# Earlier loads and a new order of items in a two-layer attention and mixture-of-experts kernel

## What was changed

It does four things. The first stacks of attention 1 get a place of their own at the top of SBUF; `combine_first` clears them head by head on GpSimd and loads them in step 9 of its 12 steps, and the attention no longer clears or loads them. The tile's row address in `experts_first` is read before the waits instead of after them. In `experts_second` four of the eight shared batches come before the experts and four after them, so that every count of items is shifted by `FIRST`. The weights of the first four experts are requested all at once, then the rows of the four, and the loop after that requests weights and rows of the same expert. A renewal of semaphores and the places of some tables in SBUF move as well.

```diff
 def combine_first(p, c, early):       # sync engine, step s of B + 4
+                if s == LOAD_STACKS:                                 # 9
+                    sp.wait_ge(q_rows_set, 2)
+                    sp.wait_ge(k_rows_set, 2)
+                    sp.wait_ge(kv.stored[0], 2 * kv.STORES)
+                    sp.wait_ge(q.stored[0], 2 * 32)
+                    for part in (0, 1):
+                        load_stacks(sp, c, 1, k_stack, q_stack, 0, part, stacks_loaded[part])
...
+                if s < H:                                            # GpSimd
+                    ins = nc.gpsimd.memset(q_stack[:, rows].bitcast(fp32), 0.0)
+                    ins = nc.gpsimd.memset(k_stack[:, rows].bitcast(fp32), 1.0)
 def attention(...):
-            for part in (0, 1):
+            for part in (() if early else (0, 1)):
                 load(0, 0, part)
-            for heads in (slice(0, HH), slice(HH, H)):
+            for heads in (() if early else (slice(0, HH), slice(HH, H))):
                 nc.vector.memset(KS[0][:, heads].bitcast(fp32), 1.0)
 def experts_first(p, c):
+                row = sp.value_load(ROW[0:1, bass.ds(j, 1)], min_val=0, max_val=E0 * N - P)
                 sp.wait_ge(x_turned, j + 1)
                 sp.wait_ge(row_made, j * 2 + 2)
-                row = sp.value_load(ROW[0:1, bass.ds(j, 1)], min_val=0, max_val=E0 * N - P)
 def experts_second(p, c, R, F):
+    FIRST = 4
-            in_steps(sp, E1, [(1, load_rows), (0, load_weights)], NB)
+            for u in range(NB):
+                load_weights(u, u)
+            for u in range(NB):
+                load_rows(u, u)
+            in_steps(sp, E1, [(0, behind_first(load_weights)), (0, behind_first(load_rows))], NB)
...
+            pe.wait_ge(F.shared_low, 1)
+            shared(0, FIRST)
             in_steps(pe, E1, [(0, turn), (1, up), (2, down)], NB)
-            in_steps(pe, B, [(0, up of shared batch b), (2, down of shared batch b)])
+            shared(E1 + FIRST, B - FIRST)
```

More of the change, by code:

```diff
@@ L516, in first_projections, with load_stacks, attention @@
     kv.psum.close()
-def attention(p, c, l, R, fill, F=None):
+def load_stacks(sp, c, l, k_stack, q_stack, b, part, loaded):
+    heads = slice(part * HM, (part + 1) * HM)
+    for name, buf, parts in (("kd", k_stack, (0, 1, 0)), ("qd", q_stack, (0, 0, 1))):
+        for row, hl in enumerate(parts):
+            src = c[f"{name}{l}"][hl, bass.ds(b, 1), part].rearrange("o (e h) t -> (o e) (h t)", h=HM)
+            sp.dma_start(buf[row * DH:(row + 1) * DH, heads].rearrange("e h t -> e (h t)").bitcast(fp32), src).then_inc(loaded, 16)
+def attention(p, c, l, R, fill, F=None, early=None):
     nc = p.nc
@@ L535, in attention @@
     start = p.top
-    KS, QS = zip(*[[p.sb(f"{n}_stack{l}{u}", [P, H, S], fp32r) for n in "kq"] for u in (0, 1)])
     V = [p.sb(f"v{l}{u}", [P, TB, H, HV], fp32) for u in (0, 1)]
@@ L550, in attention @@
     OT = p.sb(f"attn_t{l}", [P, KT, S], fp32)
+    below_stacks = p.top
+    KS, QS = [None, None], [None, None]
+    for u in (1, 0):
+        if u == 0 and early:
+            KS[0], QS[0] = early
+        else:
+            KS[u], QS[u] = (p.sb(f"{n}_stack{l}{u}", [P, H, S], fp32r) for n in "kq")
+    if fill:
+        p.top = below_stacks
+        tables_over_stacks(p, c)
     p.top = start
-    if fill:
-        tables_over_stacks(p, c)
-        p.top = start
     psum = ExitStack()
@@ L659, in load @@
                     sp.wait_ge(shifted, (b - 2) * H + (part + 1) * HH)
[L660 to L665, removed]
+                load_stacks(sp, c, l, KS[u], QS[u], b, part, loaded[u][part])
             def load_v(b, u):
@@ L1515, in tables_over_stacks @@
 def tables_over_stacks(p, c):
-    c["w2"] = p.sb("m0_w2", [P, E0, HT0, D], fp32)
+    pair = 2 * H * S * 4
+    second = p.top
     for n, w in (("b1", H0), ("b2", D)):
         c["m0_" + n] = p.sb(f"m0_{n}b", [P, E0, w], fp32)
-    c["above_tables"] = p.top
+    assert p.top <= second + pair
+    c["below_tables"], p.top = second, second + pair
+    c["w2"] = p.sb("m0_w2", [P, E0, HT0, D], fp32)
     c["tables_loaded"] = p.sem("m0_tables_loaded")
@@ L1617, in place_first @@
     psum.close()
-    p.top = c["above_tables"]
 def experts_first(p, c):
@@ L1644, in experts_first @@
     rs = p.sb("h_rstd", [P, NB], fp32)
+    assert p.top <= c["below_tables"]
     p.top = start
@@ L1813, in use_of, with combine_first @@
     return (j - u) // buffers
-def combine_first(p, c):
+def combine_first(p, c, early):
     nc = p.nc
@@ L1825, in combine_first @@
     AFTER_KV, AFTER_STATS, AFTER_Q = 2, 3, 8
+    LOAD_STACKS = 9
     yk = [p.sb(f"y_rows{n}", [P, K0, TB, D], fp32) for n in range(NB)]
@@ L1833, in combine_first @@
     kv, q = KeysAndValues(p, c, 1), Queries(p, c, 1)
+    k_stack, q_stack = early
+    assert p.top <= c["early_stacks"]
     p.top = start
+    q_rows_set, k_rows_set = p.sem("q_rows_set1"), p.sem("k_rows_set1")
+    stacks_loaded = [p.sem(f"kqv_loaded10{part}") for part in (0, 1)]
     loaded = p.sem("ln_loaded")
@@ L1892, in _ @@
                     nc.gpsimd.tensor_tensor(rs[:, u:u + 1], ve[:, u:u + 1], c["minus_half"][:, 0:1], ALU.pow).then_inc(rstd_done, 1)
+                if s < H:
+                    rows = slice(s, s + 1)
+                    last = s == H - 1
+                    ins = nc.gpsimd.memset(q_stack[:, rows].bitcast(fp32), 0.0)
+                    if last:
+                        ins.then_inc(q_rows_set, 2)
+                    ins = nc.gpsimd.memset(k_stack[:, rows].bitcast(fp32), 1.0)
+                    if last:
+                        ins.then_inc(k_rows_set, 2)
                 if s >= AFTER_STATS and (s - AFTER_STATS) % TB == 0:
@@ L2146, in load_weights, with behind_first @@
                         .then_inc(w_loaded[u], 16)
+            def behind_first(load):
+                return lambda e, u: None if isinstance(e, int) and e < NB else load(e, u)
             def load_rows(e, u):
@@ L2194, in add_rows @@
             def add_rows(e, u):
-                pool.wait_ge(F.y_copied, e + 1 + 2)
+                pool.wait_ge(F.y_copied, e + FIRST + 1 + 2)
                 pool.wait_ge(meta, (e + 1 + NB) * METAS)
@@ L2222, in turn @@
                 pe.wait_ge(x_loaded[u], use_of(e, u, NB) * 32 + 32)
-                pe.wait_ge(F.x_low, e + 1)
+                pe.wait_ge(F.x_low, e + FIRST + 1)
                 for k in range(KT):
@@ L2233, in up, with shared @@
                 pe.wait_ge(w23_low, e * 2 + 1 + 2 * NB)
-                F.up(pe, e, u % 2, lambda part: upw[part][u % 2], CAP)
+                F.up(pe, e + FIRST, u % 2, lambda part: upw[part][u % 2], CAP)
             def down(e, u):
                 pe.wait_ge(w23_low, e * 2 + 2 + 2 * NB)
-                F.down(pe, e, u % 2, lambda part: dnw[part][u], SLOT_TILES)
+                F.down(pe, e + FIRST, u % 2, lambda part: dnw[part][u], SLOT_TILES)
+            def shared(first, n):
+                for s in range(n + 2):
+                    if s < n:
+                        F.up(pe, first + s, s % 2, lambda part: F.shared_parts[part][:, 0:2], S)
+                    if s >= 2:
+                        F.down(pe, first + s - 2, s % 2, lambda part: F.shared_parts[part][:, 2], [(0, P), (P, P)])
+            pe.wait_ge(F.shared_low, 1)
+            shared(0, FIRST)
             in_steps(pe, E1, [(0, turn), (1, up), (2, down)], NB)
-            pe.wait_ge(F.shared_low, 1)
-            in_steps(pe, B, [(0, lambda b, u: F.up(pe, E1 + b, u, lambda part: F.shared_parts[part][:, 0:2], S)),
-                             (2, lambda b, u: F.down(pe, E1 + b, u, lambda part: F.shared_parts[part][:, 2], [(0, P), (P, P)]))])
+            shared(E1 + FIRST, B - FIRST)
         @block.scalar
@@ L2248, in high_slots @@
                 act.wait_ge(x_turned, e + 1 + NB)
-                F.high_x(act, e, u % 2, ps_x[:, :, 0:CAP], CAP)
+                F.high_x(act, e + FIRST, u % 2, ps_x[:, :, 0:CAP], CAP)
             def high_weights(e, u):
                 act.wait_ge(w_loaded[u], use_of(e, u, NB) * 48 + 48)
-                act.wait_ge(F.up_made, (e + 1) * HT1)
+                act.wait_ge(F.up_made, (e + FIRST + 1) * HT1)
                 nc.scalar.activation(upw[0][u % 2][:], w[u][:, 0:2], ACT.Copy).then_inc(w_high, 1)
-                act.wait_ge(F.down_made, e + 1)
+                act.wait_ge(F.down_made, e + FIRST + 1)
                 nc.scalar.activation(dnw[0][u][:], w[u][:, 2], ACT.Copy).then_inc(w_high, 1)
             def copy_y(e, u):
-                act.wait_ge(F.down_made, e + 1 + NB)
+                act.wait_ge(F.down_made, e + FIRST + 1 + NB)
                 act.wait_ge(meta, (e + 1 + NB) * METAS)
@@ L2267, in copy_y, with shared @@
                 ins.then_inc(F.y_copied, 1)
[L2269 to L2272, removed]
+            def shared(first, batches):
+                n = len(batches)
+                for s in range(n + 1):
+                    if s < n:
```

(42 more changed lines are left out.)

## The program it belongs to

```python
# layer 0 mixture: 8 experts, 2 per token, layer norm inside, then residual + layer norm
h = einsum('td,edh->teh', xf, w1) + b1; h = gelu(ln(h)); y = einsum('teh,ehd->ted', h, w2) + b2
x = ln(einsum('ted,te->td', y, combine) + xf, ln_g, ln_b)
# layer 1 attention: softmax(q k^T) v over 16 heads, output projection
# layer 1 mixture: 32 experts, 4 per token, 320 slots per expert, plus a shared expert for all tokens
h = silu(xe @ w1) * (xe @ w3); out = (h @ w2) * weight      # xe: the 320 rows of one expert
y = scatter_add(out)                                        # four parts per token
z = silu(xf @ sw1) * (xf @ sw3) @ sw2                       # shared expert
return y + z
```

## Where the time went without the edit

| what | value |
|---|---|
| median of 3 runs | 1234.58 us |
| profiled execution, its own time | 1236.7 us |
| profiled execution, span | 1234.9 us |
| PE (TensorE matmul) busy | 952.0 us, 77% |
| DVE (VectorE) busy | 741.6 us, 60% |
| ACT (ScalarE) busy | 498.8 us, 40% |
| POOL (GpSimd) busy | 440.3 us, 36% |
| mean DMA rate over the span | 165 GB/s |

### Its profile

How to read it: one execution, slowest core, us unless ns; L and a number is a source line. 1 busy time by engine, 2 the same in 40 slices (tenths; PEclk the granted TensorE clock), 3 DMA queues, 4 the chain that set the end, 5 groups by cost and what they waited for, 6 DMA issues and landing times. The chain is left out here.

```text
span 1234.9 us, 23558 instructions
## 1 busy us (share of the span) xinstructions
PE 952.0 (77%) x6065; PEld 753.7 (61%) x6066; DVE 741.6 (60%) x2320; ACT 498.8 (40%) x1040; POOL 440.3 (36%) x537
## 2 busy tenths in 40 slices
PE   2948899898528999984845997888507999999883
PEld 2836677676314666663734775666306888888783
DVE  3556467665526666656937676776625666666564
ACT  1412344445203444431521654455205666666530
POOL 1030013332412443342212114244443666666633
PEclk9967899999658999996985999999758999999997
DMA  5887877885722333316749766573127666666154
GB/s 196 297 206 173 180 167 192 189 208 204 267 78 94 105 120 121 122 64 200 270 149 167 158 125 162 117 182 118 44 86 213 206 202 211 204 198 197 54 190 157
DMA packets 128853, 203.49 MB, mean 165 GB/s; under 512 B 15436, under 2 KB 93976, under 8 KB 125456
## 3 DMA queue, kind: packets, MB, share of 16 engines
q1 hardware_dynamic: 116464, 172.54, 50.8%
q0 software_dynamic: 10624, 27.80, 6.5%
q10 hardware_dynamic: 1696, 2.36, 0.6%
HBM read 109.98 MB, written 93.72 MB: 165 GB/s over the span
## 5 line engine op out<-in xcount | busy, mean ns | idle before, releaser
L900 DVE TENSOR_REDUCE neg_max<-ps_s 128x2 f32<-128x512 f32 x256 | 171.5, 686 | 91.8 <-PE ps_s L736 81.0
L1048 ACT ACTIVATE probs<-ps_p 128x512 f32<-128x512 f32 x256 | 150.6, 598 | 182.7 <-PE ps_p L764 178.3
L736 PE MATMUL ps_s<-k_stack,q_stack 65*128 65x256 f32 (+1 forms) x512 | 136.8, 366 | 33.2 <-DMA q_stack<-qd 21.0
L764 PE MATMUL ps_p<-q_stack,k_stack 128*128 128x256 f32 x512 | 126.6, 332 | 0.0
L736 PEld LDWEIGHTS ps_s<-k_stack,q_stack 65*128 65x128 f32 (+1 forms) x512 | 98.5, 215 | 44.6 <-issue 21.0
L2205 POOL DMA_INDIRECT expert_parts<-ye,sum_row x96 | 105.3, 1097 | 25.1 <-issue 25.1
L1508 POOL DMA_INDIRECT slots_in<-m_xn,slot x96 | 94.9, 989 | 33.6 <-issue 33.6
L764 PEld LDWEIGHTS ps_p<-q_stack,k_stack 128*128 128x128 f32 x512 | 100.0, 195 | 10.9
L1736 ACT ACTIVATE ht<-ps_m0ht,m_ln 128x128 f32<-128x128 f32 x160 | 60.2, 457 | 91.4 <-PE ps_m0ht L1707 91.4
L1699 PE MATMUL ps_m0h<-m_w,xgt 128*128 x160 | 81.0, 630 | 10.8 <-ACT xgt L1729 9.5
L1269 POOL TENSOR_TENSOR m_rstd<-m_var,minus_half 128x2 f32<-128x2 f32 x16 | 11.6, 724 | 206.6 <-DVE m_var L1263 198.6
(11 more groups left out here) (279 smaller groups left out, 2465.9 us busy)
## 6 DMA issues: line engine op xcount, KB each, us to landing
m_w<-in_m_w SPq DMA_DIRECT2D x96, 256.0 KB, 3.5
slots_in<-zero_row SPq DMA_DIRECT2D x8, 2176.0 KB, 10.2
k_stack<-kd SPq DMA_DIRECT2D x96, 128.0 KB, 4.5
q_stack<-qd SPq DMA_DIRECT2D x96, 128.0 KB, 6.1
slots_in<-zero_row SPq DMA_DIRECT2D x40, 272.0 KB, 2.7
xe<-slots_in SPq DMA_DIRECT2D x32, 272.0 KB, 2.6
kd<-k_parts SPq DMA_DIRECT2D x32, 256.0 KB, 2.7
vd<-v_ones SPq DMA_DIRECT2D x16, 512.0 KB, 3.7
```

The lines of the kernel that those rows point to most:

```text
L736: last = nc.tensor.matmul(bank[:, qt], QS[u][0:rows, n, qt * P:(qt + 1) * P], KS[u][0:rows, n], start=not masked, stop=not masked or qt == ...
L764: last = nc.tensor.matmul(bank[:, kt], KS[u][:, h, kt * P:(kt + 1) * P], QS[u][:, h], start=in_rows and not masked, stop=not masked and in ...
L900: nc.vector.tensor_reduce(NMAX[u][:, :, n], ps_s[n % 2][:], AX.X, ALU.max, negate=True).then_inc(reduced, 1)
L1048: nc.scalar.activation(PT[:, h % NP], ps_p[h % 2][:], ACT.Exp).then_inc(probs_done, 1)
```

## Timing with the edit

Run time stayed within half a per cent, down by 0.43%.

The changed kernel takes 1229.0 us (median of 20 runs, 1223.28 to 1236.24) against 1234.07 us (20 runs) before: ratio 0.9957, 95% interval 0.9944 to 0.9971, so 3.6 to 6.9 us faster. The forecast was 1225.5 us, in a range of 1216 to 1234.

The account below looks back on a forecast made before the run. The prediction took TensorE to bound most of the kernel, with the change acting at three places where it waits. Early stacks 6, new mixture 2 and tile rows 1 gave 9 us off, so 1225.5 us, range 1216 to 1234.

Parts of the forecast that it names:

- Tile rows: Tile stage: only the first wait for tiles is large, 7.3 of 12.8 us, and stays; reading rows early saves 1 us.
- Early stacks: Attention, layer two: first stacks cleared and loaded during the combine stage; about 6 us off.
- first maximum: Layer two attention's first maximum: from 657.71 to 651.5 us, with VectorE's 3.47 us clear and about 1.6 us set-up still ahead.
- carries through whole: After layer two attention's start: the 6 us gain lasts, because VectorE and TensorE then go at their own pace.
- New mixture: Second mixture: experts start 7 us later, the end saves 9 us; net 2 us off.
- first expert's turn: Second mixture: put near 936.5 us, as rows are requested behind twelve weight transfers instead of three; experts start 7 us later.
- the low clock: Second mixture, about 911 to 936 us: the first of four shared batches filling TensorE's idle 28.81 us runs at this clock.
- The tail: Second mixture's end, sums from 1192.93 to 1226.95 us: saves 9 us.
- first sum: Second mixture's end: keeps its place relative to the last expert, behind four shared batches either way.
- the beat of 4.5 us: Second mixture's end: sums after the first go at their loads' pace, about 4.5 us, instead of the shared batches' 5.7 us.

## Looking back

### Why the prediction was right in its range and wrong in its terms

The kernel became 5.3 us faster (ratio 0.9957, interval 0.9944 to 0.9971) where 9 us were forecast. That is inside the range, but by luck: all three terms were off, and their errors cancelled. A gain of 0.43% is also under the 0.5% that the forecast gave its largest chance, 0.68; what came had 0.23. Alone, the early read of the tile rows gave 9.4 us (6.0 to 12.6), the early stacks 1.6 us (from 3.8 faster to 0.7 slower), and the new mixture cost 3.1 us (0.9 to 5.4). The sum, 7.9 us, agrees with 5.3 within these intervals. The main cause of the gain is the early read of the tile's row: it shortened the stage of 40 tiles by 5.1 us (mean of the four kernels with it against the three with one late read), and no other part of the change gained clear of the noise alone.

**Tile rows: 1 us forecast, 9.4 measured alone.** This is the step that failed. The forecast took the 12.8 us that TensorE waited directly for tiles, gave 7.3 of them to the first tile, and left 1 us to win. But the wait stands in a loop: the sync engine may ask for a tile's rows only when an earlier tile has its output row, which is worked out from the buffer that the new rows go into, and the later tile can be turned (transposed on TensorE) only when they land. The read of the address stood between the two. Part of TensorE's wait shows up under another name, as a wait for ScalarE's copy of the turned tile: over the whole stage (340 to 570 us) 8.5 to 9.7 us in the three kernels with one late read and 2.7 to 4.5 us in the four with an early one, while the direct row stays where it was (11.9 us after). The sync engine's own row, from 366 to 535 us of the kernel before, names what it waits for, the output row that VectorE makes:

```profile
SPq L1667 <- DVE part_row L1785: 99.7, 36, 8.2
```

With the read ahead of the waits the request follows after 0.4 us instead of 1.04; with the late read doubled, after 1.58 us, and the kernel is 6.5 us slower (4.1 to 8.9). The stage of 40 tiles took 204 to 206 us with one late read, 198.5 to 201 with an early one and 212.8 with two late ones. Why the time of the early read alone fell by 9.4 us (at least 6.0), more than this stage shrank, is open. The Trainium skill, "DMA: Bandwidth & Descriptors", section "Latency and other measured facts", gives a floor of about 600 ns for a `tensor_load`, the name that this read has in the trace. The trace comes close to it: the gap changed by 0.54 to 0.66 us for each read.

**Early stacks: 6 us forecast, about 2 measured.** The place and the size of the first effect were right: the first maximum comes 5.8 us sooner after the attention's first load. The step that failed here is that this gain carries through whole: the forecast left out what the same edit pays. The renewal of semaphores, in which the engines clear them and meet, was moved ahead of the combine stage, where it adds 2.9 us. It ought to give that back at the attention's start, but there the last query stores now queue behind 1.5 MB of stack loads: the longest took 9.2 us to land instead of 4.1, and the gap stayed at 6.4 to 7.7 us (6.6 before). With the loads one step sooner the gap fell to 3.0 us, and ScalarE waited 9.02 us for a query store instead. The Trainium skill, "DMA: Bandwidth & Descriptors", section "Queues, rings and completion order", says that each DMA engine takes the descriptors of one issuer's ring in order; the 9.2 us of a store issued behind the loads agree.

**New mixture: 2 us gain forecast, 3.1 us loss measured.** The first expert's turn came 26.7 us after the block's first clear, as forecast (26.5), and the last expert's copy came 267.4 us after it instead of 258.6, 8.8 us late where 7 were forecast. From 928.47 to the forecast turn at 936.5 is 8.0 us, of which the forecast booked 7 without giving a reason. The four batches ahead did not spare the first expert the low clock either: TensorE stood idle for 2.29 us before the first rows and 1.74 us after that expert's turn, and the first expert's products took 0.47 us each until 933.6 us, at a granted clock of 0.50 (1.2 GHz), and 0.31 us after, at 0.98 (2.4 GHz). The tail gave 7.8 us in this trace, 6.9 on the mean of the four kernels with the new order against the four with the old, where 9 were forecast. Its first sum keeps its place behind four shared batches, as forecast; but the 9 us do not follow from the beat of 4.5 us that the forecast gave the other seven sums, which makes 31.5 us of the 34.0 before and saves 2.5. The seven took 26.0 us: the first two came 2.0 and 3.2 us apart and the later ones 3.6 to 5.9, behind GpSimd, which waits for the loads of the parts (22.8 us in 8 waits). So about 9 us are paid at the start for 7 to 8 at the end. The reason given for the late start was wrong in part: I put it down to the rows being requested behind twelve weight transfers. With each expert's rows requested right after its own weights the turn came at 24.5 us, without any wait for rows, and the mixture took 317.8 us instead of 317.9. So 2.2 us of the late turn belong to the order of the requests, and the rest to the four shared batches, which hold the first expert back.

The stages of the traces account for the outcome too: tiles 5.1 us shorter on the mean, the stacks' first maximum 5.8 us sooner, less 2.9 for the renewal, 1.2 for a longer attention (a spread of 2 us among kernels with the same code there) and 2.2 for the mixture; 4.6 us in all. The combine stage itself is left out: with its loads in step 9 it took 76.7 us in two kernels and 79.5 in the third, against 78 without them. What makes the attention longer was not tried.

### What to carry to other kernels

A short wait of an engine is no measure of what stands in a loop: look who waits for whom around the loop, on the queue that issues the loads above all, and take instructions that depend on nothing (here the read of an address) out from behind its semaphores. When a load is moved ahead into another stage, look what is in the queues there and which buffer or barrier waits for the stores that now land behind it. Filling an idle stretch with work from the tail pays only the difference between the two waits, and the work must fit into the stretch: the four batches ended 24.5 us after the block's first clear (with the rows requested in turn), where the first expert could otherwise be turned after 18.

### What the runs showed of the hardware

- A read of an address from SBUF into a register of the sync engine shows as 0.27 us in the trace (median), but the request that needs it came 0.54 to 0.66 us later for it.
- The longest 256 KB store took 9.2 to 9.8 us to land in the four kernels with twelve loads of 128 KB among the stores, where it took 4.1 to 4.4 us in the four without them.
- 20 to 23 executions of one kernel spread by 8 to 13 us, and one profiled execution was 3.4 to 3.9 us behind seven others before it reached any changed line: a difference of two spans was twice the difference of the medians.
